# Attention on one core: the value matmuls of wide key steps in two halves of the query columns, with scores and row maxima between them

## The chip, the cores and the metric

The kernel runs on one core of one Trainium2 chip. The metric is the device time of one execution in microseconds, lower is better; the median of three runs stands for a kernel. The core has a matrix engine (TensorE, PE in the profile; PEld are its weight loads), a vector engine (VectorE, DVE), a scalar engine (ScalarE, ACT), a general engine (GpSimd, POOL) and a DMA queue run by SyncE (SP). Each works through its own instructions in order and waits on semaphores that the others raise.

## The reference

One transformer block with modulation by a condition: causal attention with 16 heads of 8 columns over 4 batches of 1024 tokens, then a layer of 8 experts of which each token takes 2.

```python
q = apply_rope((h @ wq_w + wq_b).reshape(b, l, 16, 8)); k = ...; v = ...
scores = jnp.einsum('bnqh,bnkh->bnqk', q, k) / jnp.sqrt(8)
scores = jnp.where(causal, scores, finfo.min)
attn = softmax(scores, axis=-1)
ctx = jnp.einsum('bnqk,bnkh->bnqh', attn, v)
x = x + ga * (ctx @ wo_w + wo_b)
h = layernorm(x) * (1 + cb) + sb
x = x + gb * experts(h)          # top 2 of 8, silu(h w1) * (h w3), w2
```

## The kernel before

**Stages.** Projections and rotation of queries and keys, with a round trip through device memory; then attention; then the projection out, the second norm and the router; then the experts.

**Attention** goes over 16 units (UNITS), each of 4 heads (G) of one batch. A unit has 12 key steps (KEYS, numbered q = 0 to 11): for each of two chunks of 512 queries, the blocks of 128 keys that the mask lets through. The columns of queries that a step covers (its width) are 512, 384, 256, 128 for the steps 0 to 3, and 512, 512, 512, 512, 512, 384, 256, 128 for the steps 4 to 11. The work of a step:

- *scores* (`score`, line 1044): PE writes transposed scores, keys by queries. At widths over 256 they come in two pairs of matmuls, called a and b here, each pair with two heads into two of the three score banks (SCORE_RING). Up to 256 there is one pair only, with two heads in each bank. The second pair waits until ACT has read the first bank of the first pair.
- *exponentials* (`exp`, line 571): one ACT instruction for each bank, from the score bank into `probs`. GpSimd zeroes the masked corner of diagonal steps (line 452).
- *values* (`weigh_values`, line 1022): two steps later PE multiplies `probs` with `v_unit`, four matmuls, one for each head, side by side in 32 columns of the array each. They add into one bank (B_CTX) over a chunk. At the chunk's end ACT copies it to `cat` (line 579), PE transposes it (`turn_context`, line 1007) and DVE divides.

**Row maxima** of the next unit are made meanwhile: `max_piece` (lines 986 and 992) computes scores queries by keys, called a piece, 20 for each unit (p0 to p19), into one of two pairs of banks, with matmuls that add the mask where it is needed, and DVE takes the maximum (`reduce_piece`, line 755). `turn_neg` (line 1000) transposes a chunk's negated maxima, DVE copies them and a DMA puts them in the spare rows of the next unit's queries, so that its scores come out with the maximum subtracted. Pieces, turns of maxima and transposes of the context all take the two pairs of banks in turn: each waits until the one but last before it has been read by DVE (`bank_of`).

**The order on PE** is a list written ahead of time. For each step of scores there are four slots (G); the scores' pairs stand in slots 0 and 2, all the values of two steps before in slot 1 (VALUES_SLOT), and `fill_banks` after each slot emits what `vector_banks` has put in it. That function spreads the pieces over the slots by a cost for each piece and a time for each slot. The turns (NEG) have no cost there.

Of the kernel before, what the change touches and what calls it, by code (L numbers as in the profile page):

```python
# [30 lines left out]
CH = 512  # L31
NCH = B * L // CH
NB = L // P
CB = CH // P
G = 4
UNITS = B * NH // G
# [5 lines left out]
BUFS = 3  # L42
# [10 lines left out]
B_MAX, B_CTX = SCORE_RING, 7  # L53


def key_steps():

    out = []
    for c in range(2):
        for kb in range(CB * (c + 1)):  # L60
            out.append((c, kb, max(0, kb - CB * c) * P))
    return out


KEYS = key_steps()
NQ = len(KEYS)
DIAGONAL = [q for q, (c, kb, _) in enumerate(KEYS) if kb >= CB * c]


def score_items():  # L70

    out, begin = [], []
    for q, (_, _, off) in enumerate(KEYS):
        begin.append(len(out))
        out += [(q, hs) for hs in (((0, 1), (2, 3)) if 2 * (CH - off) <= CH else ((0,), (2,), (1,), (3,)))]
    return out, begin + [len(out)]


ITEMS, FIRST_ITEM = score_items()
NI = len(ITEMS)  # L80
SLOTS = G * NQ
VALUES_SLOT = 1
CTX_AT = [CB * G + 2, SLOTS + 2]


def max_pieces():

    def of(qb, c0, w, part):
        banks = [((0, 1), (2, 3))] if 2 * w <= CH else [((0,), (2,)), ((1,), (3,))]
        return [(b, qb, c0, w, part) for b in banks]  # L90

    out = []
    for qb in range(CB):
        out += of(qb, 0, (qb + 1) * P, 2)
    first = len(out)
    for qb in range(CB, NB):
        out += of(qb, CH, (qb - CB + 1) * P, 1) + of(qb, 0, CH, 0)
    return out, first


PIECES, FIRST_CHUNK_PIECES = max_pieces()
NP = len(PIECES)
NEG0_AT = FIRST_CHUNK_PIECES + 3
NEG1_AT = 3
EARLY = 3 * G
PIECE, NEG, CTX = "piece", "neg", "ctx"


def vector_banks():

    step = [(CH - KEYS[(q + 2) % NQ][2]) * G for q in range(NQ)]
    time = [(step[n // G] + 200 * (FIRST_ITEM[n // G + 1] - FIRST_ITEM[n // G])) / G for n in range(SLOTS)]
    cost = [150 + 2 * w * len(banks[0]) for banks, _, _, w, _ in PIECES]
    fills, place = {}, {}

    def fill(slot, kind, unit, which):
        place[kind, unit, which] = len(place)  # L120
        fills.setdefault(slot, []).append((kind, unit, which))

    def piece(slot, v, m):
        if m == NEG0_AT:
            fill(slot, NEG, v, 0)
        if m == NEG1_AT and v:
            fill(slot, NEG, v - 1, 1)
        fill(slot, PIECE, v, m)

    for m in range(NP):  # L130
        piece(-1, 0, m)
    begins = [(v, m, v + sum(cost[:m]) / sum(cost) - sum(time[SLOTS - EARLY:]) / sum(time))
              for v in range(1, UNITS) for m in range(NP)]
    i = 0
    while begins[i][2] < 1:
        piece(-1, *begins[i][:2])
        i += 1
    for s in range(SLOTS * UNITS):
        u, n = divmod(s, SLOTS)
        now = u + 1 + sum(time[:n + 1]) / sum(time)  # L140
        while i < len(begins) and begins[i][2] < now:
            piece(s, *begins[i][:2])
            i += 1
        if s == SLOTS * (UNITS - 1) - G:
            fill(s, NEG, UNITS - 1, 1)
        for c in range(2):
            if s >= CTX_AT[c] and (s - CTX_AT[c]) % SLOTS == 0:
                fill(s, CTX, (s - CTX_AT[c]) // SLOTS, c)
    fill(SLOTS * UNITS, CTX, UNITS - 1, 1)
    assert i == len(begins) and len(place) == UNITS * (NP + 4)  # L150
    return fills, place


FILLS, PLACE = vector_banks()


def build(nc, x, w_in5, cols_in, bv, wo, wgT, w1T, w3T, w2T, cT, wmod,
# [6 lines left out]
    with ExitStack() as ctx:  # L164
# [3 lines left out]
        def sem(name):  # L168
            return ctx.enter_context(nc.semaphore(name))

        ps = ctx.enter_context(nc.psum_tensor("ps", [P, 8, CH], F32))
# [24 lines left out]
        def region(*tenants):  # L196
# [21 lines left out]
        probs, v_unit, h2_hi, h2_lo, y_sb, o_sb = (  # L218
            r2[n] for n in ("probs", "v_unit", "h2_hi", "h2_lo", "y_sb", "o_sb"))
# [37 lines left out]
        S = {n: sem(n) for n in names}  # L257
# [669 lines left out]
        def _(pe):  # L927
            mm, tp = nc.tensor.matmul, nc.tensor.transpose
            pe.wait_ge(S["silu_c_done"], 1)
            for slot in range(6):  # L930
                last = mm(ps[:, 7, slot * B:(slot + 1) * B], wmod_sb[:, slot * D:(slot + 1) * D], silu_c[:],
                          start=True, stop=True)
# [64 lines left out]
            def turn_neg(v, c):  # L997
                bank = bank_of(PLACE[NEG, v, c])
                pe.wait_ge(S["neg_lo"], 2 * v + (c + 1))
                tp(ps[0:G * 2 * CB, bank, 0:P], neg_split[:, c].rearrange("p h s q -> p (h s q)").bitcast(F32), identf[:]  # L1000
                   ).then_inc(S["filled"], 1)

            def turn_context(u, c):
                bank = bank_of(PLACE[CTX, u, c])
                pe.wait_ge(S["ctx_evac"], 2 * u + (c + 1))
                for a in range(CB):
                    last = tp(ps[:, bank, a * P:(a + 1) * P], cat[:, c, a * P:(a + 1) * P], identf[:])  # L1007
                last.then_inc(S["filled"], 1)

            def weigh_values(u, q):  # L1010

                c, kb, off = KEYS[q]
                if q in DIAGONAL:
                    pe.wait_ge(S["mask_done"], len(DIAGONAL) * u + (DIAGONAL.index(q) + 1))
                else:
                    pe.wait_ge(S["score_banks_free"], NI * u + FIRST_ITEM[q + 1])
                if kb == 0:
                    pe.wait_ge(S["v_staged"], u + 1)
                    if u or c:
                        pe.wait_ge(S["ctx_evac"], 2 * u + c)  # L1020
                for h in range(G):
                    last = mm(ps[32 * h:32 * h + 32, B_CTX, off:], v_unit[:, u % BUFS, kb, h, :],  # L1022
                              probs[:, q % BUFS, h, off:], start=kb == 0, stop=kb == CB * (c + 1) - 1)
                    if q == NQ - 1 and h == G - 2:
                        last.then_inc(S["units_done"], 1)
                last.then_inc(S["probs_given_back"], 1)

            def score(u, q, j):

                c, kb, off = KEYS[q]  # L1030
                k, w, n = u % BUFS, CH - off, FIRST_ITEM[q] + j
                if j % 2 or n >= FIRST_ITEM[q + 1]:
                    return
                if kb == j == 0:
                    pe.wait_ge(neg_loaded[c], 16 * NEG_DMAS * (u + 1))
                at = NI * u + n
                if at + 1 >= SCORE_RING:
                    pe.wait_ge(S["score_banks_free"], at + 2 - SCORE_RING)
                heads = len(ITEMS[n][1])
                for i in range(heads):  # L1040
                    for bank in range(2):
                        h = ITEMS[n + bank][1][i]
                        rows = slice(PAIR * (h // 2), PAIR * (h // 2 + 1))
                        last = mm(ps[:, (at + bank) % SCORE_RING, i * w:(i + 1) * w],  # L1044
                                  k_s[k][rows, h % 2, kb * P:(kb + 1) * P],
                                  q_s[k][rows, c * CH + off:(c + 1) * CH], start=True, stop=True)
                        if i == heads - 1:
                            last.then_inc(S["scores_ready"], 1)

            def fill_banks(slot):  # L1050
                for kind, u, which in FILLS.get(slot, ()):
                    if kind == PIECE:
                        max_piece(u, which)
                    elif kind == NEG:
                        turn_neg(u, which)
                    else:
                        turn_context(u, which)
# [2 lines left out]
            pe.wait_ge(S["rope_read"], 4 * B + START)  # L1060
            fill_banks(-1)
            for g in range(NQ * UNITS + 2):
                for j in range(G):
                    if g < NQ * UNITS:
                        score(*divmod(g, NQ), j)
                    if g >= 2:
                        if j == VALUES_SLOT:
                            weigh_values(*divmod(g - 2, NQ))
                        fill_banks(G * (g - 2) + j)
            fill_banks(SLOTS * UNITS)  # L1070


# [97 lines left out]
            for half in range(2):  # L1170
                last = tp(ps[:, 5, half * P:(half + 1) * P],
                          expert_w[:, half * 2 * NB:(half + 1) * 2 * NB, :].rearrange("p n e -> p (n e)"), identf[:])
# [57 lines left out]
```

## Time and profile before

| what | value |
|---|---|
| median of 3 runs | 974.5 us (974.26 to 976.88) |
| the profiled execution, its own time | 972.87 us |
| its span in the profile | 970.8 us |
| granted PE clock, mean over it | 0.938 of full |
| PE busy / DVE busy / ACT busy | 84% / 73% / 55% |
| attention on PE | from about 108 us to about 597 us |

The profile shows one execution. Busy shares are means over stages with different limits, so the attention stage has to be read by itself. In the timeline of PE a row is a run of like matmuls: its start, its length (the end is modelled and reaches into the next row), and in brackets how long the engine sat idle before it and what ended that. The distance from one start to the next is what a row costs when no idle time stands between them.

### The profile page before, as it was taken

The numbers are of one execution on the slowest core, as the hardware profiler recorded it, in microseconds if no ns is written. First come the engines' busy times: TensorE is split into PE (matmuls) and PEld (weight loads), VectorE is DVE, ScalarE is ACT, GpSimd is POOL, SyncE is SP. The second block draws the span as 40 slices with busy tenths as digits, with TensorE's granted clock in tenths as the row PEclk, the third lists the DMA queues.
The fourth block names the chain that finished last, engine by engine and source line by source line (L and its number), as shares of the span: only waits on it lengthen the run. The fifth ranks groups of instructions, "written<-read, shape, count | busy, mean of one in ns | idle before, by whom it ended". The sixth has DMA issues, their size and how long they took to land.

```text
span 970.8 us, 15704 instructions
## 1 busy us (share of the span) xinstructions
PE 812.1 (84%) x5406; PEld 471.0 (49%) x5406; DVE 704.5 (73%) x1136; ACT 531.8 (55%) x1002; POOL 369.0 (38%) x382
## 2 busy tenths in 40 slices
PE   4767788889888898888988887665799999999997
PEld 3433333333333333333333333444578778778775
DVE  4868688788887878788878731786577777777776
ACT  3221267666776667666667675242355555555553
POOL 3674111122111221112111122743566666667664
PEclk9987599999999999999999999775799999999999
DMA  6486401111011110111001000000512222222210
GB/s 202 145 248 195 151 16 36 36 36 36 2 36 36 37 29 8 36 37 36 22 16 37 3 2 1 1 0 5 127 55 79 65 69 66 70 65 65 72 36 11
DMA packets 33257, 54.03 MB, mean 56 GB/s; under 512 B 4784, under 2 KB 14640, under 8 KB 32688
## 3 DMA queue, kind: packets, MB, share of 16 engines
q1 hardware_dynamic: 31312, 50.48, 18.4%
q10 hardware_dynamic: 1888, 2.80, 0.9%
q8 instruction: 35, 0.57, 0.2%
q14 instruction: 22, 0.18, 0.1%
HBM read 37.40 MB, written 15.34 MB: 54 GB/s over the span
## 4 chain that ended last, share of the span: by engine, by line
PE 41%; POOL 18%; issue 14%; DVE 14%; ACT 8%; DMA 2%; SPq 2%; ACTq 1%; POOLq 0%; DVEq 0%
POOL gw_f L513 16%; PE ps L1022 14%; PE ps L1044 11%; DVE neg L755 9%; PE ps L986 8%; ACT probs L571 6%; PE ps L992 2%; PE ps L1007 1%; DMA k_split<-qk_lo 1%; SPq L328 1%; DVE xn L291 1%; PE ps L957 1%; ACT k L534 1%; DMA beforej<-in_before 1%; PE ps L1102 1%
## 5 line engine op out<-in xcount | busy, mean ns | idle before, releaser
L755 DVE TENSOR_REDUCE neg<-ps 128x2 f32<-128x1024 f32 (+2 forms) x320 | 351.5, 1117 | 97.5 <-PE ps L992 60.3
L571 ACT ACTIVATE probs<-ps 128x512 f32<-128x512 f32 (+2 forms) x640 | 320.4, 555 | 178.5 <-PE ps L1044 172.1
L452 POOL TENSOR_SCALAR_AFFINE_SELECT probs<-probs 128x512 f32<-128x512 f32 x128 | 81.2, 634 | 422.7 <-ACT probs L571 422.7
L513 POOL TENSOR_TENSOR gw_f<-g_f,wb 128x512 f32<-128x512 f32 x128 | 187.5, 1480 | 105.5 <-DVE g_f L887 92.3
L1044 PE MATMUL ps<-q,k 64*128 64x512 f32 (+3 forms) x768 | 150.4, 416 | 44.6 <-ACT probs L571 44.2
L986 PE MATMUL ps<-k,q 64*128 64x512 f32 (+2 forms) x640 | 145.5, 451 | 29.6 <-DVE neg L755 27.0
L1022 PE MATMUL ps<-probs,v_unit 128*32 128x512 f32 (+3 forms) x1536 | 168.0, 510 | 0.4 <-POOL probs L452 0.2
L892 DVE TENSOR_TENSOR g_lo<-gw_f,g_hi 128x512 fp32r<-128x512 f32 x128 | 117.1, 915 | 57.4 <-ACT g_hi L638 57.0
L1044 PEld LDWEIGHTS ps<-q,k 64*128 64x128 f32 x768 | 69.0, 190 | 127.7 <-ACT probs L571 120.6
L638 ACT ACTIVATE g_hi<-gw_f 128x512 fp32r<-128x512 f32 x128 | 80.9, 632 | 77.5 <-POOL gw_f L513 70.7
L986 PEld LDWEIGHTS ps<-k,q 64*128 64x128 f32 x640 | 63.0, 193 | 110.5 <-DVE neg L755 55.8
L634 ACT ACTIVATE s_f<-ps 128x512 f32<-128x512 f32 x128 | 75.8, 592 | 62.8 <-PE ps L1135 62.8
L887 DVE TENSOR_TENSOR g_f<-ps,s_f 128x512 f32<-128x512 f32 x128 | 87.5, 684 | 24.5 <-ACT s_f L634 23.1
L1133 PE MATMUL ps<-h_hi,w_hi 128*128 (+1 forms) x256 | 101.7, 397 | 1.7 <-DVE g_f L887 1.2
L1134 PE MATMUL ps<-h_lo,w_hi 128*128 (+1 forms) x256 | 101.3, 396 | 0.0
L1135 PE MATMUL ps<-h_hi,w_lo 128*128 (+1 forms) x256 | 101.1, 395 | 0.0
L1144 PE MATMUL ps<-g_hi,w_hi 128*128 128x512 f32 x128 | 51.6, 403 | 8.2 <-DVE g_lo L892 8.1
L992 PE MATMUL ps<-maskb,identb 64*128 64x128 bf16 (+2 forms) x768 | 57.2, 229 | 0.0
L1133 PEld LDWEIGHTS ps<-h_hi,w_hi 128*128 128x128 f32 x256 | 49.0, 191 | 12.4 <-DVE g_f L887 1.4
L1135 PEld LDWEIGHTS ps<-h_hi,w_lo 128*128 128x128 f32 x256 | 49.1, 192 | 10.5
L1134 PEld LDWEIGHTS ps<-h_lo,w_hi 128*128 128x128 f32 x256 | 49.1, 192 | 10.3
L1146 PE MATMUL ps<-g_hi,w_lo 128*128 128x512 f32 x128 | 50.4, 394 | 0.0
(109 smaller groups left out, 738.7 us busy)
## 6 DMA issues: line engine op xcount, KB each, us to landing
wb<-expert_w SPq DMA_DIRECT2D x64, 256.0 KB, 3.2
q<-q_split SPq DMA_DIRECT2D x64, 104.0 KB
k<-k_split SPq DMA_DIRECT2D x64, 96.0 KB
q_split<-qk_hi SPq DMA_DIRECT2D x16, 256.0 KB, 3.2
k_split<-qk_hi SPq DMA_DIRECT2D x16, 256.0 KB, 3.4
x_sb<-in_x SPq DMA_DIRECT2D x4, 512.0 KB, 4.9
q_split<-qk_lo SPq DMA_DIRECT2D x8, 256.0 KB, 3.4
k_split<-qk_lo SPq DMA_DIRECT2D x8, 256.0 KB, 3.5
```

The lines of the kernel that those rows point to most:

```text
L452: nc.gpsimd.affine_select(out=tile, in_=tile, compare_op=ALU.is_ge, fill=0.0, base=0, pattern=[[0, G], [1, P]], channel_multiplier=-1).the ...
L513: nc.gpsimd.tensor_tensor(gw_f[:, f % AHEAD, :], g_f[:, f % AHEAD, :], wb[:, f // 2, :], ALU.mult).then_inc(S["gw_done"], 1)
L571: nc.scalar.activation(probs[:, q % BUFS, heads[0]:heads[-1] + 1, off:], ps[:, at % SCORE_RING, 0:len(heads) * (CH - off)].rearrange("p (h ...
L755: nc.vector.tensor_reduce(dst, src, axis=X, op=ALU.max, negate=True).then_inc(S["emptied"], 1)
L887: nc.vector.tensor_tensor(g_f[:, f % AHEAD, :], ps[:, 2 * (f % 2) + 1, :], s_f[:, f % AHEAD, :], ALU.mult).then_inc(S["g_done"], 1)
L892: nc.vector.tensor_tensor(g_lo[:, f % AHEAD, :], gw_f[:, f % AHEAD, :], g_hi[:, f % AHEAD, :].bitcast(F32), ALU.subtract).then_inc(S["glo_ ...
L986: last = mm(ps[:, bank + n, 0:heads * w], q_s[k][rows(n), qb * P:(qb + 1) * P], k_s[k][rows(n), first:first + heads, c0:c0 + w], start=Tru ...
L1022: last = mm(ps[32 * h:32 * h + 32, B_CTX, off:], v_unit[:, u % BUFS, kb, h, :], probs[:, q % BUFS, h, off:], start=kb == 0, stop=kb == CB ...
L1044: last = mm(ps[:, (at + bank) % SCORE_RING, i * w:(i + 1) * w], k_s[k][rows, h % 2, kb * P:(kb + 1) * P], q_s[k][rows, c * CH + off:(c + 1 ...
L1133: mm(bank, hi[:, fs], h2_hi[:, tok], start=True, stop=False)
L1134: mm(bank, hi[:, fs], h2_lo[:, tok], start=False, stop=False)
L1135: last = mm(bank, lo[:, fs], h2_hi[:, tok], start=False, stop=True)
```

## The change

The values of a step that is wider than 256 columns are issued in two halves of its columns (256 and 256, or 192 and 192), the first after the scores' pair a and the second after pair b. A step now has two slots (HALVES) in place of four, and after each half come that slot's pieces. Steps of 256 and 128 columns keep one group of values, in the first slot. The planner gets another time for each slot, from PE's and ACT's work in it, and counts 350 ns of DVE for a turn of maxima, at its own place in the order.

```diff
-SLOTS = G * NQ
-VALUES_SLOT = 1
-CTX_AT = [CB * G + 2, SLOTS + 2]
+HALVES = 2
+SLOTS = HALVES * NQ
+CTX_AT = [HALVES * CB + 1, SLOTS + 1]
...
-    step = [(CH - KEYS[(q + 2) % NQ][2]) * G for q in range(NQ)]
-    time = [(step[n // G] + 200 * (FIRST_ITEM[n // G + 1] - FIRST_ITEM[n // G])) / G for n in range(SLOTS)]
-    cost = [150 + 2 * w * len(banks[0]) for banks, _, _, w, _ in PIECES]
...
+        exps = 0.84 * G * s + 170 * len(range(FIRST_ITEM[(q + 2) % NQ], FIRST_ITEM[(q + 2) % NQ + 1]))
+        scores, values = (0.57 * s + 370 if s > CH // 2 else 400), 1.66 * v + 145
+        return max(exps, 1.45 * (scores + values))
...
+        if m == NEG0_AT:
+            events.append((NEG, 0, 350))
+        events.append((PIECE, m, 150 + 2 * w * len(banks[0])))
...
-            def weigh_values(u, q):
+            def weigh_values(u, q, half):
...
+                w = CH - off
+                cuts = [off, off + w // 2, CH] if w > CH // 2 else [off, CH, CH]
+                lo, hi = cuts[half:half + 2]
+                if lo == hi:
+                    return
                 for h in range(G):
-                    last = mm(ps[32 * h:32 * h + 32, B_CTX, off:], v_unit[:, u % BUFS, kb, h, :],
-                              probs[:, q % BUFS, h, off:], start=kb == 0, stop=kb == CB * (c + 1) - 1)
+                    last = mm(ps[32 * h:32 * h + 32, B_CTX, lo:hi], v_unit[:, u % BUFS, kb, h, :],
+                              probs[:, q % BUFS, h, lo:hi], start=kb == 0 and half == 0,
+                              stop=kb == CB * (c + 1) - 1, skip_group_check=True)
...
-                last.then_inc(S["probs_given_back"], 1)
+                if hi == CH:
+                    last.then_inc(S["probs_given_back"], 1)
...
-                for j in range(G):
+                for half in range(HALVES):
                     if g < NQ * UNITS:
-                        score(*divmod(g, NQ), j)
+                        score(*divmod(g, NQ), half)
                     if g >= 2:
-                        if j == VALUES_SLOT:
-                            weigh_values(*divmod(g - 2, NQ))
-                        fill_banks(G * (g - 2) + j)
+                        weigh_values(*divmod(g - 2, NQ), half)
+                        fill_banks(HALVES * (g - 2) + half)
```

**PE, the wide steps.** The first place is the middle of a unit, the scores of step 7 (pair b) and step 8 (pair a) with the values of steps 5 and 6. In the rows of before, `ps<-q,k` are scores, `ps<-k,q` a piece, `ps<-probs,v_unit` values and `ps<-maskb,identb` masks; x4 in a row of values are the four heads.

```order
L1022 MATMUL ps<-probs,v_unit 32x512 x4
L986 MATMUL ps<-k,q 128x512 x2
L1044 MATMUL ps<-q,k 128x512 x2
L986 MATMUL ps<-k,q 128x512 x2
L1044 MATMUL ps<-q,k 128x512 x2
L1022 MATMUL ps<-probs,v_unit 32x512 x4
```

The changed kernel at the same scores (its lines 1068, 1044 and 1002 are the old 1044, 1022 and 986):

```order
L1044 MATMUL ps<-probs,v_unit 32x256 x4
L1002 MATMUL ps<-k,q 128x512 x2
L1068 MATMUL ps<-q,k 128x512 x2
L1044 MATMUL ps<-probs,v_unit 32x256 x4
L1002 MATMUL ps<-k,q 128x512 x2
L1068 MATMUL ps<-q,k 128x512 x2
L1044 MATMUL ps<-probs,v_unit 32x256 x4
```

Between any two pairs of scores there is now a half of values and a piece. Before, a whole group of values stood behind pair a and at most one piece or two behind pair b.

**PE, the turn of the first maxima.** The second place is the step of scores 4, with the transpose of the negated maxima (`ps<-identf,neg_split`). Before:

```order
L1022 MATMUL ps<-probs,v_unit 32x384 x4
L986 MATMUL ps<-k,q 128x512 x2
L1044 MATMUL ps<-q,k 128x512 x2
L1022 MATMUL ps<-probs,v_unit 32x256 x4
L986 MATMUL ps<-k,q 128x512 x2
L1044 MATMUL ps<-q,k 128x512 x2
L1000 MATMUL ps<-identf,neg_split 32x128
L986 MATMUL ps<-k,q 128x512 x2
```

And now:

```order
L1044 MATMUL ps<-probs,v_unit 32x192 x4
L1002 MATMUL ps<-k,q 128x512 x2
L1044 MATMUL ps<-probs,v_unit 32x192 x4
L1002 MATMUL ps<-k,q 128x512 x2
L1068 MATMUL ps<-q,k 128x512 x2
L1044 MATMUL ps<-probs,v_unit 32x256 x4
L1068 MATMUL ps<-q,k 128x512 x2
L1016 MATMUL ps<-identf,neg_split 32x128
L1002 MATMUL ps<-k,q 128x512 x2
```

The piece p8, which stood between the values and pair b of step 4, has moved ahead of pair a, so values and a pair of scores lie between it and the turn.

**PE, the transpose of the context.** The third place is the scores of step 2 with the values of step 0 of the unit. Before, the transpose (`ps<-identf,cat`) came ahead of p6, whose matmuls have 256 columns:

```order
L1044 MATMUL ps<-q,k 128x256 x4
L986 MATMUL ps<-k,q 128x512 x2
L992 MATMUL ps<-maskb,identb 128x128 x2
L992 MATMUL ps<-maskb,identb 128x64 x2
L1022 MATMUL ps<-probs,v_unit 32x512 x4
L1007 MATMUL ps<-identf,cat 128x128 x4
L986 MATMUL ps<-k,q 128x256 x2
```

Now it comes behind p6, and the first half of the values stands directly behind the scores:

```order
L1068 MATMUL ps<-q,k 128x256 x4
L1044 MATMUL ps<-probs,v_unit 32x256 x4
L1002 MATMUL ps<-k,q 128x512 x2
L1008 MATMUL ps<-maskb,identb 128x128 x2
L1008 MATMUL ps<-maskb,identb 128x64 x2
L1044 MATMUL ps<-probs,v_unit 32x256 x4
L1002 MATMUL ps<-k,q 128x256 x2
L1008 MATMUL ps<-maskb,identb 128x256 x2
L1008 MATMUL ps<-maskb,identb 128x2x64 x2
L1023 MATMUL ps<-identf,cat 128x128 x4
```

So the transpose now waits for p5 to be read by DVE, where it waited for p4.

## Rows read from the trace of the kernel before

**Rows 1.** The page's first part: busy time by engine.

```profile
PE 812.1 (84%) x5406; PEld 471.0 (49%) x5406; DVE 704.5 (73%) x1136; ACT 531.8 (55%) x1002; POOL 369.0 (38%) x382
```

**Rows 2.** Waits between 150 and 570 us: total, times, longest.

```profile
PEld ps L1044 <- ACT probs L571: 96.6, 137, 0.9
...
PE ps L986 <- DVE neg L755: 19.2, 27, 0.9
```

**Rows 3.** Timeline of PE over one unit: start, length, work, idle before.

```profile
329.04 0.50 PE L1044 MATMUL ps<-q,k 64*128 64x256 f32 x4 [0.58 <-ACT probs L571]
...
331.38 0.38 PE L986 MATMUL ps<-k,q 64*128 64x256 f32 x2
...
331.75 0.42 PE L1044 MATMUL ps<-q,k 64*128 64x128 f32 x4
...
333.22 0.40 PE L1044 MATMUL ps<-q,k 64*128 64x512 f32 x2
333.54 0.64 PE L1022 MATMUL ps<-probs,v_unit 128*32 128x256 f32 x8
334.11 0.50 PE L986 MATMUL ps<-k,q 64*128 64x512 f32 x2
...
334.78 0.28 PE L1000 MATMUL ps<-identf,neg_split 128*32 128x128 f32 x1
335.94 0.50 PE L986 MATMUL ps<-k,q 64*128 64x512 f32 x2 [0.87 <-DVE neg L755]
...
337.58 0.50 PE L1044 MATMUL ps<-q,k 64*128 64x512 f32 x2 [0.32 <-ACT probs L571]
...
338.76 0.50 PE L1044 MATMUL ps<-q,k 64*128 64x512 f32 x2 [0.45 <-ACT probs L571]
...
341.70 0.50 PE L1044 MATMUL ps<-q,k 64*128 64x512 f32 x2
342.25 0.45 PE L986 MATMUL ps<-k,q 64*128 64x384 f32 x2
...
342.73 1.07 PE L1022 MATMUL ps<-probs,v_unit 128*32 128x512 f32 x8
343.72 0.50 PE L986 MATMUL ps<-k,q 64*128 64x512 f32 x2
344.06 0.40 PE L1044 MATMUL ps<-q,k 64*128 64x512 f32 x2
344.29 0.40 PE L986 MATMUL ps<-k,q 64*128 64x512 f32 x2
345.14 0.49 PE L1044 MATMUL ps<-q,k 64*128 64x512 f32 x2 [0.45 <-ACT probs L571]
...
348.16 0.45 PE L1044 MATMUL ps<-q,k 64*128 64x384 f32 x2 [0.34 <-ACT probs L571]
...
350.55 0.51 PE L1044 MATMUL ps<-q,k 64*128 64x256 f32 x4 [0.34 <-ACT probs L571]
...
354.20 0.47 PE L1044 MATMUL ps<-q,k 64*128 64x512 f32 x2
354.61 0.64 PE L1022 MATMUL ps<-probs,v_unit 128*32 128x256 f32 x8
...
359.30 0.50 PE L1044 MATMUL ps<-q,k 64*128 64x256 f32 x4 [0.58 <-ACT probs L571]
359.63 0.40 PE L986 MATMUL ps<-k,q 64*128 64x512 f32 x2
```

**Rows 4.** Timeline of DVE in the same unit.

```profile
333.43 2.46 DVE L755 TENSOR_REDUCE neg<-ps 128x2 f32<-128x1024 f32 x2 [0.56 <-PE ps L986]
...
360.17 1.23 DVE L755 TENSOR_REDUCE neg<-ps 128x2 f32<-128x1024 f32 x1 [0.44 <-PE ps L992]
```

**Rows 5.** Timeline of PE: a turn of maxima one unit earlier.

```profile
303.08 0.28 PE L1000 MATMUL ps<-identf,neg_split 128*32 128x128 f32 x1
```

**Rows 6.** By windows: PE, PEld, DVE, ACT, POOL busy, clock, DMA.

```profile
308.00:311.00 3.00, 3.00 (x19) 0.84 (x18) 1.23 (x1) 1.24 (x3) 0.00 (x0) 0.61 0.00 0
```

More of the change, by code:

```diff
@@ L104, with columns, step_time @@
 NEG1_AT = 3
-EARLY = 3 * G
+EARLY = 3 * HALVES
 PIECE, NEG, CTX = "piece", "neg", "ctx"
+SHARE = (0.5, 0.5)
 def vector_banks():
-    step = [(CH - KEYS[(q + 2) % NQ][2]) * G for q in range(NQ)]
-    time = [(step[n // G] + 200 * (FIRST_ITEM[n // G + 1] - FIRST_ITEM[n // G])) / G for n in range(SLOTS)]
-    cost = [150 + 2 * w * len(banks[0]) for banks, _, _, w, _ in PIECES]
+    def columns(q):
+        return CH - KEYS[q % NQ][2]
+    def step_time(q):
+        s, v = columns(q + 2), columns(q)
+        exps = 0.84 * G * s + 170 * len(range(FIRST_ITEM[(q + 2) % NQ], FIRST_ITEM[(q + 2) % NQ + 1]))
+        scores, values = (0.57 * s + 370 if s > CH // 2 else 400), 1.66 * v + 145
+        return max(exps, 1.45 * (scores + values))
+    time = [step_time(n // HALVES) * SHARE[n % HALVES] for n in range(SLOTS)]
+    events = []
+    for m, (banks, _, _, w, _) in enumerate(PIECES):
+        if m == NEG1_AT:
+            events.append((NEG, 1, 350))
+        if m == NEG0_AT:
+            events.append((NEG, 0, 350))
+        events.append((PIECE, m, 150 + 2 * w * len(banks[0])))
+    cost = [t for _, _, t in events]
     fills, place = {}, {}
@@ L121, in fill, with event @@
         fills.setdefault(slot, []).append((kind, unit, which))
[L123 to L133, printed above, removed]
+    def event(slot, v, kind, which):
+        before = int((kind, which) == (NEG, 1))
+        if v >= before:
+            fill(slot, kind, v - before, which)
+    for kind, which, _ in events:
+        event(-1, 0, kind, which)
+    begins = [(v + sum(cost[:m]) / sum(cost) - sum(time[SLOTS - EARLY:]) / sum(time), v, kind, which)
+              for v in range(1, UNITS) for m, (kind, which, _) in enumerate(events)]
     i = 0
-    while begins[i][2] < 1:
-        piece(-1, *begins[i][:2])
+    while begins[i][0] < 1:
+        event(-1, *begins[i][1:])
         i += 1
@@ L140, in vector_banks @@
         now = u + 1 + sum(time[:n + 1]) / sum(time)
-        while i < len(begins) and begins[i][2] < now:
-            piece(s, *begins[i][:2])
+        while i < len(begins) and begins[i][0] < now:
+            event(s, *begins[i][1:])
             i += 1
-        if s == SLOTS * (UNITS - 1) - G:
+        if s == SLOTS * (UNITS - 1) - HALVES:
             fill(s, NEG, UNITS - 1, 1)
@@ L1008, in turn_context @@
                 last.then_inc(S["filled"], 1)
-            def weigh_values(u, q):
+            def weigh_values(u, q, half):
                 c, kb, off = KEYS[q]
[L1013 to L1020, printed above, removed]
+                if half == 0:
+                    if q in DIAGONAL:
+                        pe.wait_ge(S["mask_done"], len(DIAGONAL) * u + (DIAGONAL.index(q) + 1))
+                    else:
+                        pe.wait_ge(S["score_banks_free"], NI * u + FIRST_ITEM[q + 1])
+                    if kb == 0:
+                        pe.wait_ge(S["v_staged"], u + 1)
+                        if u or c:
+                            pe.wait_ge(S["ctx_evac"], 2 * u + c)
+                w = CH - off
[3 more added lines that the diff above has]
+                    return
                 for h in range(G):
-                    last = mm(ps[32 * h:32 * h + 32, B_CTX, off:], v_unit[:, u % BUFS, kb, h, :],
-                              probs[:, q % BUFS, h, off:], start=kb == 0, stop=kb == CB * (c + 1) - 1)
+                    last = mm(ps[32 * h:32 * h + 32, B_CTX, lo:hi], v_unit[:, u % BUFS, kb, h, :],
+                              probs[:, q % BUFS, h, lo:hi], start=kb == 0 and half == 0,
+                              stop=kb == CB * (c + 1) - 1, skip_group_check=True)
                     if q == NQ - 1 and h == G - 2:
                         last.then_inc(S["units_done"], 1)
-                last.then_inc(S["probs_given_back"], 1)
+                if hi == CH:
+                    last.then_inc(S["probs_given_back"], 1)
             def score(u, q, j):
                 c, kb, off = KEYS[q]
-                k, w, n = u % BUFS, CH - off, FIRST_ITEM[q] + j
-                if j % 2 or n >= FIRST_ITEM[q + 1]:
+                k, w, n = u % BUFS, CH - off, FIRST_ITEM[q] + 2 * j
+                if n >= FIRST_ITEM[q + 1]:
                     return
```

## The prediction

> **What bounds the kernel now.** I read the page first: PE is busy 84% of the span, DVE 73%, ACT 55% [rows 1]. No other engine is near PE, and the change touches only the attention stage, so that stage has to be taken by itself. Next the waits inside it: PE's weight loads for scores stand 96.6 us behind ACT in 137 places, and its pieces 19.2 us behind DVE in 27 [rows 2]. So PE's own order sets the pace, and what is left to win are the places where the next thing in that order is not ready. Then the timeline of PE over one unit, from the scores of key step 2 to the same scores of the next unit: 329.04 to 359.30, that is 30.26 us [rows 3]. The reader should note each bracket with idle time. Before the piece behind the turn of maxima it is 0.87 for DVE. Before scores it is 0.32 (step 5, pair b), 0.45 (6a), 0.45 (8a), 0.34 (9a), 0.34 (10) and 0.58 (2), all for ACT [rows 3]. Last I looked at the clock: in the stretch from 308 us it is granted at 0.61 of full [rows 6], a fall from the 2.4 GHz level to the 1.2 GHz one for part of it, behind PE's thinnest stretch, that of the turn and of the steps 4 to 6. The turn of one unit starts at 303.08, the next at 334.78: 31.70 us, 1.44 more than a unit with the clock whole [rows 3, 5]. The trace has three such units between the first turn and the last, 92 us apart.
>
> **Work that is added.** Eight of the 12 steps are wide, so a unit has 8 groups of values more. A group of 512 columns takes 0.99 (342.73 to 343.72), one of 256 takes 0.57 (333.54 to 334.11) [rows 3]: two halves take 1.14, which is 0.15 more. I take the same 0.15 for halves of 192 columns, which no row shows. Around a group two more prices hang. Scores followed by values take 0.41 (354.20 to 354.61), while a pair followed by another pair takes 0.34 (343.72 to 344.06): 0.07 for the way in. That pair stood right behind values; the next, right behind another pair, takes 0.23 (344.06 to 344.29): 0.11 for the way out [rows 3]. If a split pays all three it costs 0.33, if only the run itself, 0.15. Between the ends I take 0.26: the way in is paid nearly always, the way out only where no mask stands between. That gives 8 x 0.26 = +2.08 us for each unit.
>
> The pages have a rule that speaks against this change. The Trainium skill, TensorEngine Tiling (Array Packing), in the section on tiling modes, says that changing the tiling mode, and not just the tile, drains the engine. Scores and pieces use 64 rows by 128 columns here and values 128 by 32, so each new group of values is two such changes. The rows of this case agree in that a pair behind another kind costs more; by the rule every split would pay 0.33, and a unit +2.64 us.
>
> **Waits that go.** (1) With half a group of values and a piece between any two pairs of scores, a wide half step lasts 0.41 + 0.57 + 0.34, some 1.3 us. ACT's own cycle from pair to pair is 1.18 (337.58 to 338.76 [rows 3]), so scores 8a, 9a and 10 wait no more. For 8a that is the distance 344.29 to 345.14 less 0.34, or 0.51; for the two others 0.34 of idle and 0.07 of modelled end, as there: -1.33. (2) The piece behind the turn came 1.16 after it (334.78 to 335.94), with the turn itself 0.28 long: a wait of 0.88 [rows 3]. It waits for DVE to read p8. Two maxima in a row take DVE 2.46 [rows 4], and p8 is now issued 0.34 ahead of scores 4a with p7 another 0.9 before that. The two are read some 1.8 after 4a starts, and p9's turn comes at 1.18 + 0.34 + 0.28 = 1.80: nothing is left of the wait. But scores 4b now stand behind values alone, 0.32 + 0.57 = 0.89 after 4a, and ACT's cycle lets them start at 1.18: +0.29. Together -0.59. (3) Piece p13 came 0.55 after scores 7a where 0.34 is its due (341.70, 342.25 [rows 3]); it no longer follows a transpose so closely: -0.21. (4) Piece p11 moves ahead of scores 6a, into the time in which PE waited for ACT there anyway; that wait, the idle 0.45 at 338.76 [rows 3], covers its 0.34. If it were not covered it would cost its 0.34 as before. -0.34.
>
> **Waits that come.** (5) The transpose of the context now follows p6 and needs p5 read. DVE starts on p5 0.54 after PE's first row of it (359.63 to 360.17) and takes 1.23 [rows 3, 4], so it is free at 1.82. PE gets there after p5 with its masks (0.53), half the values (0.57) and p6, 0.37 to the next row (331.38 to 331.75 [rows 3]) and some 0.1 more ahead of a transpose: 1.57. +0.25. Behind it stand the scores of step 3, for which ACT waits, so nothing hides it. (6) The first half of the values of steps 0 and 4 stands right behind a pair of scores; ACT must have copied the last context out by then, and p5 or p11 used to cover that copy. No row shows that order; between nothing, if the copy is done, and some 0.2 in each place, if ACT comes to it as late as before, I take 0.1: +0.2. (7) Values behind 8b are followed at once by scores 9a, without a piece, at 0.41 + 0.57 = 0.98, under the cycle of 1.18: +0.20. Unchanged are the waits at scores 2, at 5b and 6a taken together, and at the second turn, where the order stays. The DMAs that bring the maxima back have more than 7 us before their scores, and no DMA is issued anew.
>
> **The sum.** A unit: 2.08 - 1.33 - 0.59 - 0.21 - 0.34 + 0.25 + 0.20 + 0.20 = +0.26 us. Fifteen units carry pieces, the last of them in part: 14.5 x 0.26 = +3.8. In the last unit the halves ease ACT's waits and cost their own 0.15 each; I let these cancel (within 1 us). The clock: the thin stretch from the turn to 6a loses its largest gap, 0.87, and carries two more pieces (p10 and p11, of which one was there), so I expect the three falls to be gone: 3 x 1.44 = -4.3. Total -0.5 us. The profiled execution had 972.87 us for a span of 970.8, so 2.1 lie outside the span and stay. The median of the runs, 974.5, is 1.6 above that execution. 972.9 - 0.5 + 1.6 = 974.0 us.
>
> **The rivals.** *Even*, as above: the added work and the waits that it fills are of one size. 971.6 to 977.4 us; a measurement of this kernel tells 0.3%, 2.9 us, from no change. Chance 0.34.
>
> *The way in and out costs nothing more.* The gaps of 0.34 before scores show that PE has slack at several places, and if the ways in and out fall into what is left, a split costs 0.15: 8 x 0.11 x 14.5 = 12.8 us less, 961 us. Against it: where no bracket stands, in 342.73 to 344.29, the prices are paid in full. Chance 0.22. *The new waits do not come*: without (5) and (6) it would be 0.45 x 14.5 = 6.5 less, 967.5 us. They hang on margins of 0.1 to 0.25 us. Chance 0.14.
>
> *Each change of shape is paid in full*, way in, run and way out, 0.33: 8 x 0.07 x 14.5 = 8.1 more, 982 us. It decides for slower as soon as a split costs more than 0.285, by which the sum passes 2.9 us. Chance 0.15. It is what the rule of the skill's tiling page would make of this order. *The clock still falls*: the stretch stays ACT's, four pairs at 1.18, and another thin one, from the second turn to the context's transpose, gets a new wait. Then the 4.3 are not won: 978.3 us. Chance 0.15. The Trainium skill, TensorE: Matmul & The Clock Gate, says that the half rate is the default and activity releases it, which would put such falls where PE is thinnest; the trace agrees with 0.61 behind the thin stretch.
>
> That the change does nothing is no rival: the waits (1) hang directly on the order.
>
> **The numbers.** Faster by over 0.3% is 0.22 + 0.14 = 0.36, within it 0.34, slower 0.15 + 0.15 = 0.30. The range takes in the fast rival at 961 nearly and the full price with one more fall of the clock, 984: 962 to 984. The forecast's own range is 971.6 to 977.4.
>
> **What the profile after would show.** Groups of values with 256 and 192 columns at 0.57 and some 0.46 from start to start. No idle before scores 8a and 10, 0.2 before 9a. The piece behind the first turn with an idle under 0.2 in place of 0.87, and a new one of 0.2 before scores 4b. A new idle of some 0.2 before the context's transpose behind p6. A unit of about 30.5 us, all of them alike, with the clock at 1.00 from 150 to 570 us. The forecast falls if a unit with the whole clock is under 30.2 (splits cheaper, or more waits gone than I counted) or over 30.8, or if units of 32 us still occur.

## The result

The changed kernel takes 982.66 us (median of 20 runs, 977.83 to 989.16), the kernel before 974.14 us (20 runs): a ratio of 1.0081, 95% interval 1.0057 to 1.0105. It is slower by 0.8%, where the forecast was 974.0 us and no change that can be told. The time lies inside the wide range of 962 to 984 us, but outside the forecast's own of 971.6 to 977.4: the likeliest case was wrong. In the comparisons here and below disturbed executions are left out.

The page of the changed kernel, first its busy times and then, from the costliest groups, the values, pieces and scores:

```profile
span 981.7 us, 17752 instructions
...
PE 850.6 (87%) x6430; PEld 503.3 (51%) x6430; DVE 707.4 (72%) x1136; ACT 532.0 (54%) x1002; POOL 369.1 (38%) x382
...
L1044 PE MATMUL ps<-probs,v_unit 128*32 128x256 f32 (+2 forms) x2560 | 193.3, 376 | 2.6 <-POOL probs L468 0.2
L1002 PE MATMUL ps<-k,q 64*128 64x512 f32 (+2 forms) x640 | 158.2, 491 | 15.6 <-DVE neg L771 13.8
L1068 PE MATMUL ps<-q,k 64*128 64x512 f32 (+3 forms) x768 | 149.0, 412 | 24.0 <-ACT probs L587 19.9
```

PE is busy for 38 us more than in [rows 1], and the span is 11 us longer. So the waits did shrink, by less than the work grew. The waits between 150 and 570 us, total, times, longest:

```profile
DVE neg L771 <- PE ps L1008: 64.7, 108, 2.2
...
PEld ps L1068 <- ACT probs L587: 45.3, 81, 0.8
DVE neg L771 <- PE ps L1002: 15.3, 28, 0.7
PE ps L1068 <- ACT probs L587: 13.1, 27, 0.6
```

And in the kernel before, beside [rows 2]:

```profile
DVE neg L755 <- PE ps L992: 48.0, 103, 1.5
...
PE ps L1044 <- ACT probs L571: 34.3, 83, 0.6
DVE neg L755 <- PE ps L986: 31.9, 59, 0.7
```

The weight loads of scores wait half as long for ACT (45.3 us where it was 96.6) and the scores themselves 13.1 where it was 34.3. DVE waits for PE's pieces as long as before (80.0 and 79.9 us). So the matrix engine's own order is the bound even more than it was. Part of one unit in PE's timeline, from scores 2 (333.94) on; compare [rows 3]:

```profile
333.94 0.50 PE L1068 MATMUL ps<-q,k 64*128 64x256 f32 x4 [0.58 <-ACT probs L587]
334.52 0.64 PE L1044 MATMUL ps<-probs,v_unit 128*32 128x256 f32 x8
335.09 0.50 PE L1002 MATMUL ps<-k,q 64*128 64x512 f32 x2
335.43 0.26 PE L1008 MATMUL ps<-maskb,identb 64*128 64x128 bf16 x4
335.61 0.64 PE L1044 MATMUL ps<-probs,v_unit 128*32 128x256 f32 x8
336.18 0.38 PE L1002 MATMUL ps<-k,q 64*128 64x256 f32 x2
...
337.01 0.66 PE L1023 MATMUL ps<-identf,cat 128*128 128x128 f32 x4 [0.26 <-DVE neg L771]
337.59 0.44 PE L1068 MATMUL ps<-q,k 64*128 64x128 f32 x4
...
339.65 0.40 PE L1068 MATMUL ps<-q,k 64*128 64x512 f32 x2
...
341.17 0.28 PE L1016 MATMUL ps<-identf,neg_split 128*32 128x128 f32 x1
341.38 0.50 PE L1002 MATMUL ps<-k,q 64*128 64x512 f32 x2
...
344.29 0.51 PE L1068 MATMUL ps<-q,k 64*128 64x512 f32 x2 [0.40 <-ACT probs L587]
344.87 0.64 PE L1044 MATMUL ps<-probs,v_unit 128*32 128x256 f32 x8
...
350.43 0.40 PE L1068 MATMUL ps<-q,k 64*128 64x512 f32 x2
...
352.93 0.44 PE L1068 MATMUL ps<-q,k 64*128 64x384 f32 x2
```

The reader should see four things. The piece behind the turn follows at once (341.17, 341.38), so the 0.87 is gone. Scores 8a and 9a (350.43, 352.93) have no bracket. The transpose has a new one of 0.26. And the values behind scores 2 and 6a come 0.58 after them (333.94 to 334.52, 344.29 to 344.87), where the change's own scores to values elsewhere take 0.33 to 0.43. No bracket marks that: the idle falls under the modelled end of the scores. The rows of ACT and DVE in the same place show what the values and the transpose waited for:

```profile
333.78 0.59 ACT L595 ACTIVATE cat<-ps 128x512 f32<-128x512 f32 x1
335.73 1.23 DVE L771 TENSOR_REDUCE neg<-ps 128x2 f32<-128x1024 f32 x1 [1.35 <-PE ps L1008]
```

ACT's copy of the last context ends at 334.37, and the values start at 334.52. DVE is done with p5 at 336.96, and the transpose starts at 337.01.

From one first turn to the next a unit takes 30.88 us, in 13 of 14 cases, against 30.26. By stretches between the same scores (us, medians over the units, worked out from such starts):

| from scores to scores | before | forecast's terms add | measured after | change |
|---|---|---|---|---|
| 2 to 4a | 4.19 | +1.21 | 5.72 | +1.53 |
| 4a to 6a | 5.54 | -0.93 | 4.65 | -0.89 |
| 6a to 8a | 6.38 | -0.44 | 6.14 | -0.24 |
| 8a to 10 | 5.41 | -0.10 | 5.13 | -0.28 |
| 10 to 0a | 3.65 | +0.52 | 4.16 | +0.51 |
| 0a to 2 | 5.09 | 0 | 5.10 | +0.01 |
| a unit | 30.26 | +0.26 | 30.90 | +0.64 |

The third column deals the forecast's terms out to their places (p8 with its 0.34 goes from the second stretch to the first). Most of what the forecast missed stands in one stretch, 2 to 4a (0.32). From 6a to 8a it missed another 0.20, and from 8a to 10 it was 0.18 too high.

The clock by windows in the changed kernel: PE, PEld, DVE, ACT, POOL busy, granted clock, DMA share, GB/s.

```profile
121.00:124.00 3.00, 3.00 (x22) 1.14 (x22) 1.75 (x2) 0.19 (x2) 0.98 (x2) 0.54 0.82 173
...
551.00:554.00 3.00, 3.00 (x26) 0.94 (x20) 1.22 (x1) 0.96 (x2) 1.27 (x2) 0.53 0.03 7
```

And in the kernel before:

```profile
118.00:121.00 3.00, 3.00 (x30) 1.24 (x26) 1.51 (x2) 1.25 (x4) 0.98 (x2) 0.80 0.93 284
```

The three falls in the middle of the attention are gone: no unit there is longer than the others. But in the first unit the clock rises only after 121 us, and there is a fall at 551 us.

### The profile page after: what moved, and what is told of

Same layout as the page of the kernel before. It is cut to its first block, busy times and chain, and to the rows that moved or that the text cites. A ratio compares the mean times of both kernels' runs of the same rounds, so it can differ in the third digit from the quotient of the medians.

```text
span 981.7 us, 17752 instructions
## 1 busy us (share of the span) xinstructions
PE 850.6 (87%) x6430; PEld 503.3 (51%) x6430; DVE 707.4 (72%) x1136; ACT 532.0 (54%) x1002; POOL 369.1 (38%) x382
## 4 chain that ended last, share of the span: by engine, by line
PE 47%; POOL 18%; issue 15%; DVE 11%; ACT 5%; DMA 2%; SPq 1%; POOLq 0%; DVEq 0%; ACTq 0%
POOL gw_f L529 17%; PE ps L1044 15%; PE ps L1068 12%; PE ps L1002 12%; DVE neg L771 5%; ACT probs L587 4%; PE ps L1008 2%; PE ps L1023 2%; DMA x_sb<-in_x 1%; PE ps L1125 1%; DVE stats L296 1%; PE ps L973 1%; DVE xn L307 1%; POOL qk_f L437 1%; ACT g_hi L654 1%
## 5 line engine op out<-in xcount | busy, mean ns | idle before, releaser
L1044 PE MATMUL ps<-probs,v_unit 128*32 128x256 f32 (+2 forms) x2560 | 193.3, 376 | 2.6 <-POOL probs L468 0.2
L1002 PE MATMUL ps<-k,q 64*128 64x512 f32 (+2 forms) x640 | 158.2, 491 | 15.6 <-DVE neg L771 13.8
L1044 PEld LDWEIGHTS ps<-probs,v_unit 128*32 128x32 f32 x2560 | 52.4, 109 | 70.4 <-issue 58.4
```

Source lines behind the costliest of these rows:

```text
L1002: last = mm(ps[:, bank + n, 0:heads * w], q_s[k][rows(n), qb * P:(qb + 1) * P], k_s[k][rows(n), first:first + heads, c0:c0 + w], start=Tru ...
L1044: last = mm(ps[32 * h:32 * h + 32, B_CTX, lo:hi], v_unit[:, u % BUFS, kb, h, :], probs[:, q % BUFS, h, lo:hi], start=kb == 0 and half == 0 ...
```

## The experiments

All times are ratios to the kernel before, run beside it on the same chip. "A unit" is the distance between first turns with the whole clock.

**Halves with nothing between** (the kernel before):

```diff
-                for h in range(G):
-                    last = mm(ps[32 * h:32 * h + 32, B_CTX, off:], ...
+                parts = [(off, off + w // 2), (off + w // 2, CH)] if w > CH // 2 else [(off, CH)]
+                for lo, hi in parts:
+                    for h in range(G):
+                        last = mm(ps[32 * h:32 * h + 32, B_CTX, lo:hi], ...
```

> The kernel before, with the two halves of wide values one right behind the other, nothing between them. Theory A (a group of values costs 0.15 us beyond its columns because the engine changes from scores or pieces to values and back): two halves together take 0.99 to 1.00 us as one whole does, a unit stays at 30.26 us, ratio to before 1.000 within 0.003. Theory B (the 0.15 us is the price of each group of four matmuls, whatever stands before it): 8 x 0.15 = 1.2 us more in a unit, of which ACT's waits take back some 0.5; about 10 us, ratio 1.010.

Measured: ratio 1.0027 (1.0009 to 1.0044), a unit 30.31 us. Its PE timeline:

```profile
333.06 1.07 PE L1025 MATMUL ps<-probs,v_unit 128*32 128x256 f32 x16
334.06 0.66 PE L1007 MATMUL ps<-identf,cat 128*128 128x128 f32 x4
...
335.36 0.86 PE L1025 MATMUL ps<-probs,v_unit 128*32 128x192 f32 x16
336.15 0.50 PE L986 MATMUL ps<-k,q 64*128 64x512 f32 x2
```

Two halves of 256 take 1.00 together, what one whole takes, and two of 192 take 0.79. Apart they take 0.57 each. So it is theory A: the 0.15 is no price of a group but of what is put between the two. The rule of the Trainium skill that the prediction weighed (TensorEngine Tiling (Array Packing), tiling modes: a change of the mode drains the engine) fits this: the trace agrees, with 1.14 us for two groups apart and 1.00 for two together. That the 0.14 is such a drain, and not for example a weight load that no longer hides behind the matmuls, no run here shows. Of the 2.6 us by which the ratio is over one, the unit's 0.05 explains 0.8. Five of its units in the trace have a fall of the clock, against three in that of before; whether the rest comes from this was not settled.

**Whole values in the new plan:**

```diff
-                cuts = [off, off + w // 2, CH] if w > CH // 2 else [off, CH, CH]
+                cuts = [off, CH, CH]
```

> The changed kernel with its new plan and two slots, but every group of values whole, in the first slot. If the loss lies in the splits, this is faster than the changed kernel (30.88 us for a unit). By walking the order with the rows of before and after I expect the opposite: p5 and p6, and p7 and p8, are now issued back to back and p9 and the context's transpose wait 0.65 and 0.9 us for DVE, and scores 8a, 9a wait for ACT; a unit of 31.5 to 31.8 us, 990 to 996 us, ratio 1.018.

Measured: ratio 1.0331 (1.0301 to 1.0362), a unit 32.57 us. The direction was as walked, the size more. Its waits in one unit:

```profile
346.95 0.66 PE L1023 MATMUL ps<-identf,cat 128*128 128x128 f32 x4 [0.95 <-DVE neg L771]
...
351.64 0.50 PE L1002 MATMUL ps<-k,q 64*128 64x512 f32 x2 [0.60 <-DVE neg L771]
...
357.65 0.66 PE L1023 MATMUL ps<-identf,cat 128*128 128x128 f32 x4 [0.48 <-DVE neg L771]
...
361.08 0.50 PE L1068 MATMUL ps<-q,k 64*128 64x512 f32 x2 [0.46 <-ACT probs L587]
```

I had walked the first, second and fourth; the third, the first chunk's transpose waiting for p12, I had not. In this plan the halves are what keeps two pieces apart, and without them PE stands before DVE.

**Three splits in the old plan**, and **all eight in the old plan.** In the kernel before, with its four slots, the second half goes into slot 3:

```diff
+SPLIT = (5, 6, 7)        # all eight: (0, 1, 4, 5, 6, 7, 8, 9)
...
+                cuts = [off, off + w // 2, CH] if q in SPLIT else [off, CH, CH]
...
-                        if j == VALUES_SLOT:
-                            weigh_values(*divmod(g - 2, NQ))
+                        if j in (VALUES_SLOT, VALUES_SLOT + 2):
+                            weigh_values(*divmod(g - 2, NQ), j // 2)
```

> The kernel before with its plan and four slots; only the values of steps 5, 6 and 7, which stand beside wide scores, are split, second half in the slot after pair b. Theory A (splits beside narrow scores and the new plan's waits lose what the splits beside wide scores win): from 7a to 10 a unit goes from 8.85 to about 7.9 us, a unit is 29.3 to 29.5, 960 to 964 us, ratio 0.987. Theory B (every split costs 0.33 and frees nothing that lasts, the waits come back at the next pair): 3 x 0.33 more and the waits as before, ratio 1.01.

> The kernel before with its plan and four slots, all eight wide groups split as in the changed kernel. Tells the plan from the splits. If the changed plan (p8 early, transpose behind p6, values right behind scores) carries the loss, this is at before or faster, a unit of 30.0 to 30.3 us, ratio 0.995 to 1.001; if the splits carry it, it is near the changed kernel, 30.9 us and 1.008.

Measured: three splits 0.9897 (0.986 to 0.9933), a unit 29.51; eight splits 1.0003 (0.9981 to 1.0025), a unit 30.33. The splits of 5, 6 and 7 win 0.75 us in a unit, as theory A had it: 7a to 10 went from 8.85 to 8.07. The five others lose 0.82 again: 0.37 of it between scores 2 and 4a (steps 0 and 1) and 0.26 between 10 and 0a (steps 8 and 9). And eight splits in the old plan cost 0.07, in the new one 0.62: the rest of the loss is in where the new plan and the new order put things.

**The transpose ahead of p6** (the changed kernel):

```diff
-CTX_AT = [HALVES * CB + 1, SLOTS + 1]
+CTX_AT = [HALVES * CB + 1, SLOTS]
```

> The changed kernel with the context's transpose of the second chunk one slot earlier, behind p5 and ahead of p6, so that it waits for p4 and not for p5. If the wait for p5 (0.26 us idle in the trace, 0.4 by starts) is part of the loss, the stretch from scores 2 to 3 goes from 3.66 to about 3.2 us, a unit from 30.88 to 30.45, ratio to before 1.001 to 1.003. If that wait only comes back at the next turn or piece, a unit stays at 30.8 to 30.9 and the ratio at 1.008.

Measured: 1.0007 (0.9982 to 1.0031), a unit 30.65. Half of the 0.4 was won. The other half only moved: PE now waits before p6.

```profile
334.26 0.66 PE L1023 MATMUL ps<-identf,cat 128*128 128x128 f32 x4
334.85 0.64 PE L1044 MATMUL ps<-probs,v_unit 128*32 128x256 f32 x8
335.66 0.39 PE L1002 MATMUL ps<-k,q 64*128 64x256 f32 x2 [0.17 <-DVE neg L771]
```

The ratio fell by more (7 us) than 0.23 in 15 units, 3.5 us. The spans of the two traces differ by 7.8 us: 3.2 of it are the units, 1.0 the changed kernel's fall at 551 us, 1.7 the end of the attention behind the last first turn, where the clock was granted at 0.96 in place of 0.93, and 1.8 lie in stages that the edit does not touch.

**A piece ahead of the first half in steps 0 and 4** (the changed kernel):

```diff
+                        begins = half == 0 and KEYS[(g - 2) % NQ][1] == 0
+                        if begins:
+                            fill_banks(HALVES * (g - 2) + half)
                         weigh_values(*divmod(g - 2, NQ), half)
-                        fill_banks(HALVES * (g - 2) + half)
+                        if not begins:
+                            fill_banks(HALVES * (g - 2) + half)
```

> The changed kernel, but in the steps 0 and 4 of the values the first slot's piece stands ahead of the first half of the values, as before the change, so that it covers ACT's copy of the last context. If values right behind scores that must wait for the copy are the loss (scores to values 0.58 in place of 0.43 in both places, and p6's neighbour delayed), the stretch from 2 to 3 goes from 3.66 to about 2.9 us and 6a to 6b from 1.53 to 1.35; a unit of 29.9 to 30.1, ratio 0.990 to 0.995. If the loss is spread over the eight splits and has nothing to do with these two places, ratio 1.006 to 1.008.

Measured: 0.9879 (0.9848 to 0.9911), a unit 30.02. The stretch from 2 to 3 went from 3.66 to 2.84:

```profile
327.25 0.50 PE L1068 MATMUL ps<-q,k 64*128 64x256 f32 x4 [0.58 <-ACT probs L587]
327.59 0.39 PE L1002 MATMUL ps<-k,q 64*128 64x512 f32 x2
...
328.01 1.07 PE L1044 MATMUL ps<-probs,v_unit 128*32 128x256 f32 x16
329.01 0.38 PE L1002 MATMUL ps<-k,q 64*128 64x256 f32 x2
...
329.50 0.66 PE L1023 MATMUL ps<-identf,cat 128*128 128x128 f32 x4
330.09 0.44 PE L1068 MATMUL ps<-q,k 64*128 64x128 f32 x4
```

Three things go at once there: the values no longer wait for ACT's copy (0.25 by starts), the two halves stand together and cost one way in and out less (some 0.3), and p5 is read by the time of the transpose (0.26). These add up to the 0.82. The edit does not part them. At step 4 it gave little: 6a to 6b 1.53 to 1.47, where 1.35 was expected. What holds scores 6b there was not tested.

**The turns without time in the plan:**

```diff
-            events.append((NEG, 1, 350))
+            events.append((NEG, 1, 0))
-            events.append((NEG, 0, 350))
+            events.append((NEG, 0, 0))
```

> The changed kernel with the planner's time for a turn of the maxima set from 350 ns to 0. The first turn and p9 move up to the first slot of step 4, right behind p7 and p8, and p9 waits for p8 ahead of scores 4b. If the counted time is worth something, the wait of about 0.6 us there is back, scores 4b come over a microsecond later, and a unit is 31.2 to 31.6; ratio 1.015 or more. If the count does nothing, 30.9 and 1.008.

Measured: 1.0164 (1.012 to 1.0208), a unit 31.01. From 4a to 4b it took 2.22 us in place of 1.08, as expected, but 2 to 3 fell from 3.66 to 2.66, since p5 had moved out of it. So the turns' time is worth only 0.13 us in a unit. That the ratio is up by 0.8% all the same goes with the clock: four of the 14 units in its trace had falls, and two of those took 34.85 us. The trace is that of the longest of its six executions (1008.70 us, the shortest 989.84).

**Four splits, the changed plan**; then **with the piece ahead**; then **step 4 whole too:**

```diff
+SPLIT = (4, 5, 6, 7)               # last: (5, 6, 7)
+PIECE_FIRST = (0, 1, 4, 8, 9)      # first of the three: none
-                cuts = [off, off + w // 2, CH] if w > CH // 2 else [off, CH, CH]
+                cuts = [off, off + w // 2, CH] if q in SPLIT else [off, CH, CH]
...
+                        piece_first = half == 0 and (g - 2) % NQ in PIECE_FIRST
...
```

> The changed kernel, its plan and order, but only the values of steps 4 to 7, which stand beside wide scores, are split; those of 0, 1, 8 and 9 are whole in the first slot. If the splits beside narrow scores are a loss wherever the pieces stand, this wins about 4 x 0.3 us in a unit: 29.7 us, ratio 0.990. If in this plan they keep p5 from p6 and p7 from p8, so that DVE is done in time, leaving them out brings the waits for DVE of the kernel with whole values (2 to 3 in 4.09, 4b to 5a in 1.79 us): by its stretches a unit of 31.4 us, ratio 1.015 to 1.018.

> As the one before (steps 4 to 7 split, the others whole), and in the steps 0, 1, 4, 8 and 9 the first slot's piece stands ahead of the values and keeps the two pieces apart. By the rows: 2 to 3 2.8, 3 to 4a 1.65, 10 to 11 1.66, 11 to 0a 2.0, the rest as in the kernel with the piece ahead in 0 and 4 (a unit of 30.05): 29.1 us, ratio 0.975 to 0.982. If the changed plan itself is what loses, 30 us or more.

> As the one before, with step 4 whole as well: its scores 6a and 6b lie in the stretch where the transpose of the context already gives ACT time. By the rows 6a to 7a goes from 3.53 to 3.1 us: a unit of 28.65 to 28.8 us, ratio 0.968 to 0.975. If ACT waits come instead, no better than the one with step 4 split.

Measured: 1.0111 (1.0077 to 1.0146) with a unit of 31.29; 0.9891 (0.9858 to 0.9924) with 29.93; 0.9875 (0.9837 to 0.9912) with 29.40. The first kernel's unit came as walked, its ratio a little lower. The second unit I had put at 29.1: 3 to 4a took 2.11 where I had 1.65, and 11 to 0a 2.35 where I had 2.0. With the pieces ahead, the next piece stands right behind p6 or p0 and PE is idle before it (0.12 and 0.17 us, the latter for DVE). The third won the 0.5 us that step 4 was to give, but from the longer unit: 29.40 where 28.65 to 28.8 were expected. The ratio hardly followed. In the two traces the attention, from the first scores to the last transpose of the context, is 4.2 us shorter in the third kernel, with 5 falls of the clock (1.3 us each) against 2. The stages behind it, which the edit does not touch, took 9.6 us more there, with stretches of 20 us at a granted clock of 0.91 where the second had 1.00.

**Values 5, 6, 7 split, p7 and p8 early**, in the old plan, run twice:

```diff
+    for u in range(UNITS - 1):
+        for which, (at, to) in {7: (6, 4), 8: (9, 5)}.items():
+            was = fills[SLOTS * u + at]
...
+            fills.setdefault(SLOTS * u + to, []).append(was.pop(0))
```

> The kernel before with the values of steps 5, 6, 7 split (0.990 of before, a unit of 29.51 us), and in addition p7 and p8 moved up by two and four slots, to the first two slots of step 1, so that DVE has read p8 by the turn. If the 0.87 us idle before p9 is worth its length, scores 5a come some 0.5 us earlier in each unit: 29.0 us, ratio 0.981 to 0.984. If ACT's cycle at 4b, 5a, 5b takes it back, 29.4 to 29.5 and 0.989.

> The same kernel as the one with values 5, 6, 7 split and p7, p8 early, once more, beside the two others: a unit of 29.24 us, ratio 0.980 to 0.985.

Measured: 0.9801 (0.9743 to 0.9859) and 0.9822 (0.9768 to 0.9876), a unit 29.24 both times. The moved pieces win 0.27 us in a unit, half of the 0.5 expected. By these ratios it is the fastest kernel of the study, 1.9% under the kernel before and 2.7% under the changed one. But its times scatter: the twelve executions lie between 953.68 and 976.75 us. The five longest had a granted clock of 0.914 to 0.922, and by the medians of all six executions each the ratios would be 0.990 and 0.985. The six executions of the kernel with the piece ahead in steps 0 and 4 lie between 963.52 and 966.59 us. So the shortest unit is shown; how much of it a single execution keeps depends on the clock.

## Why the prediction was wrong

**What held.** The waits named in (1) and (2) went as written: scores 8a, 9a and 10 without a bracket, the piece behind the turn at once. The wait in (5) came, with 0.26 of idle. (Its working has a slip: 0.54 and 1.23 are 1.77, not 1.82.) Item (4) held too: 4a to 6a takes 4.65 with p11 in it, 0.04 from its terms. In (3) the piece p13 did not follow the transpose less closely but moved ahead of it. The price of a split was nearly right: 0.24 at step 8 (10 to 11: 1.66 whole, 1.90 split), 0.28 at step 9 (1.98 and 2.26), 0.34 at step 1 (3 to 4a: 1.72 and 2.06), around my 0.26 and the rival's 0.33. Their mean of 0.29 makes eight splits 0.2 us dearer than forecast.

**The step that failed first** is the pair of new waits, and (6) above all, the values right behind the scores of steps 2 and 6. I had no row for that order and took 0.1 us in each place. The changed trace has 0.58 from scores to values in both, 0.15 to 0.25 more than elsewhere, with ACT's copy ending just before the values start. Item (5) was too small as well: from p6 to the transpose it took 0.83 (336.18 to 337.01), where p6 took 0.37 before, so it cost 0.46 by starts and not 0.25. Between scores 2 and 3 the terms add 0.61 and 0.94 was measured; these two make up the difference. The kernel with a piece ahead shows what the place is worth: 0.82 us in a unit, more than the whole loss of 0.62. I had priced the copy's wait, the split and the transpose's wait as three terms, and not seen that one and the same piece, p5, had covered all three.

**The second** is the clock. "I expect the three falls to be gone" came true in the middle, and the 4.3 us were counted as won. In the same trace the clock rose later in the first unit: from the second turn of the front to the first of unit 1, 15.24 us before and 17.38 after, +2.1 us; and the fall at 551 cost 1.0 (a unit of 31.89). Over the whole span, one minus the mean clock times the span, the changed kernel lost 62.0 us to the clock and the one before 60.6: nothing was won. Why it rose later is open. Neither the splits alone nor the new plan alone do it: that stretch took 15.52 us with all eight splits in the old plan, 15.55 with whole values in the new plan, and 15.86 in the changed kernel with the piece ahead in steps 0 and 4.

The sum with these terms: 0.62 x 14.5 = +9.0 us for the units, -4.3 for three falls, +2.1 and +1.0 for the two others: +7.8, where +7.9 was measured (0.0081 x 974). Of the 8.3 us between this and the forecast's -0.5, the units have 5.2 and the clock 3.1. That agreement is partly luck, as the profiled span grew by 10.9 us: 1.3 of it lie ahead of the attention and 2.2 behind it, in stages that the change does not touch, and the attention itself grew by 7.3.

Luck too is the nearness of the rival "each change of shape is paid in full", which named 982 us: the dearer splits make about 3 us of the miss, and it had no term for the rest. (It put the price that decides for slower at 0.285; from the sum's -0.5 it is 0.289.) The forecast's own signs of being wrong came: a unit over 30.8, and one of 31.89 at the end.

**Splits or plan?** Both. The splits of steps 5, 6 and 7 win (0.9897). The five others lose it again (1.0003 for all eight), and not only those beside narrow scores: step 4's, beside wide ones, cost 0.53 us in a unit where it was tested alone. The new order then loses 0.8% more, and that loss hangs on the piece in steps 0 and 4: with it put back, the changed kernel with all eight splits is 1.2% faster than the one before.

## What to carry to other kernels

Split a long matmul group only where another engine's cycle leaves a gap that the half fills; where nothing waits, a split only costs, here 0.24 to 0.34 us for work of another shape put between its halves. Before moving a piece of filler work, list every wait that it covers: here one piece covered a copy, kept the two halves together, and gave the vector engine time. Distances from start to start show waits that carry no idle bracket, so compare the same pair of instructions in two places.

## What the runs showed that I had not expected

Two groups of the same shape back to back cost what one of the summed width does (1.00 and 1.00 us), so cutting alone is free. The falls of the clock differ between kernels, but also between executions of one kernel. In the traces there are none in the middle units of three kernels (the changed one but for its end, the transpose ahead, the piece ahead), five in that with a unit of 29.40 us, and three in one and six in the other execution of the kernel with 29.24, at 1.3 us each. What decides it is open.

The gain of that last kernel is larger than its units: 1.0 us in each of 15 gives 15, and 17 to 19 were measured. In its first trace the span is 17.6 us shorter. The 14 units between first turns have 14.5 of that, with three falls in both kernels. The end of the attention behind them has 4.0, where the clock was granted at 1.00 in place of 0.96. The front gave 0.7, and the stages behind took 1.7 back.
